# A two-layer cross-attention kernel: VectorE's side work cut into pieces that are put off to later places in its order

## The edit

The order has a new queue `pieces`. `put_off` gives it side work, from which each slot (one call of `hook`, two or four to a layer-0 chunk and one to a layer-1 chunk) places one piece in the order, two slots later at the earliest; `drain` places all that is left ahead of work that needs it. Put off in this way are the low parts of the split weights and inputs, the parts of a value block after its copy out of PSUM, and the combination of a unit's heads (in 3 or 7 pieces, a multiplication or addition of half the columns in each but the first). The fused scores of layer 0 stand in the task list as ten tasks in place of three, the rounding of a projected part and the splitting of the row maxima come one chunk after the copy that they need, and the second rounding three chunks after it in place of two. The instructions are otherwise the same; the combination has more and shorter ones.

```diff
 
+    pieces, slot_no = deque(), [0]
+
+    def put_off(*steps):
+
+        for step in steps:
+            pieces.append((slot_no[0] + 2, step))
+
+    def drain():
+        while pieces:
+            o.add(*pieces.popleft()[1])
+
...
         o.add("split", u, m, key, i)
 
+        def first():
+            o.add("split_hi", u, m, key, i)
+
+        later.append((now[0] + 1, first))
+
         def lower():
             o.add("lower", u, m, key, i)
             done["part"][i % 2] += 1
             o.note[key[0] + "_split", u, m] = tuple(done["part"])
-        later.append((now[0] + 2, lower))
+        later.append((now[0] + (2 if phase(now[0]) == "lead" else 3), lower))
 
     def project_q(u):
...
             o.add("wq_split", u)
+            put_off(*[("wq_split_lo", u, i) for i in range(2)])
 
         def x_loads():
...
             o.add("x_split", u)
+            put_off(*[("x_split_lo", u, i) for i in range(2)])
 
         def q_task(m):
             def go():
+                drain()
                 job = o.open_job("q", u, m)
                 for k in range(NM):
...
             def go():
                 job = o.open_job("v", u, blk)
                 for k in range(NE):
+                    if k == NE - 1:
+                        drain()
                     o.add("v", u, blk, k)
                     if k < NE - 1:
                         yield
+                put_off(("v_hi", u, blk), ("v_rest", u, blk))
                 done["w"] = done["ctx"] = job
                 done["vst"] += 1
...
         def rows_task():
+            if ("neg_parts", g) not in o.nth:
+                settle()
             o.open_job("max_rows", g)
             o.add("max_rows", g)
             rows_done.add(g)
 
         def neg_task():
             o.add("neg", g)
+            later.append((now[0] + 1, lambda: o.add("neg_parts", g)))
             if g < 2:
                 rows_task()
...
 
         def fuse():
+            drain()
             o.add("fuse_root", u)
 
-        def fuse_exp():
-            o.add("fuse_exp", u)
-
-        def fuse_probs():
-            o.add("fuse_probs", u)
+        def fuse_exp(i):
+            def go():
+                o.add("fuse_exp", u, i)
+            return go
+
+        def fuse_probs(i):
+            def go():
+                o.add("fuse_probs", u, i)
+            return go
+
+        def idle():
+            pass
+        fusing = [fuse, idle] + [fuse_exp(i) for i in range(4)] + [idle] + [fuse_probs(i) for i in range(3)]
 
         def probs_rows():
...
             o.note["wo_split", u] = done["wo"]
             o.add("wo_split", u)
+            put_off(*[("wo_split_lo", u, i) for i in range(2)])
         tasks = [w_split]
         if layer == 0:
...
         tasks += [(NM, finish(m)) for m in range(NM)]
-        return [w_loads] + ([fuse, fuse_exp, fuse_probs] if layer == 0 else []) + [Pause(1)], tasks
+        return [w_loads] + (fusing if layer == 0 else []) + [Pause(1)], tasks
 
...
     def turn_head(u, h):
+        if h == 0:
+            drain()
         o.open_job("turn_head", u, h)
...
-        o.add("combine", u)
+        put_off(*[("combine", u, i) for i in range(3 if layer == 0 else 7)])
         if layer == 0:
             add_job(project_q(B + b), due_of(B + b))
...
             later.popleft()[1]()
         slot_no[0] += 1
+        if pieces and pieces[0][0] <= slot_no[0]:
+            o.add(*pieces.popleft()[1])
         for _ in range(limit):
             if not current:
...
             while values_due:
+                if h == 0 or c == 0 and h == 1:
+                    drain()
                 o.add("values", values_due.popleft(), 1)
             low_to(following)
...
                     e.wait_ge(s_free, job[key] + 1)
-                    e.tensor_copy(h[:, 0, :], f).then_inc(s_h0, 1)
+                    e.tensor_copy(part_bf[0:w, i % 2, 0, 0:n], part_f[0:w, i % 2, 0:n]).then_inc(s_h0, 1)
                 elif kind == "lower":
                     _, u, m, key, i = s
...
                         e.wait_ge(s_mem, 6)
                     e.tensor_scalar(f[:, 0:n], bank[bank_of[key]][0:w, 0:n], one[0:w, 0:1], None, ALU.mult).then_inc(s_free, 1)
+                elif kind == "v_hi":
+                    _, u, blk = s
+                    key = ("v", u, blk)
+                    i = v_nth[key]
+                    f = v_f[:, i % 2, :]
                     e.wait_ge(s_free, job[key] + 1)
-                    if layer == 1:
-                        e.tensor_copy(st[:, :, 0:DH], f[:, 0:D].rearrange("p (h d) -> p h d", d=DH)).then_inc(s_v1, 1)
-                        e.tensor_copy(st[:, :, 2 * DH:2 * DH + 1],
-                                      one[0:w, 0:1].rearrange("p (a b) -> p a b", a=1).broadcast_to([w, HEADS, 1])).then_inc(s_v2, 1)
+                    if UNITS[u][0] == 1:
+                        e.tensor_copy(v_stage[:, i % 2, :, 0:DH], f[:, 0:D].rearrange("p (h d) -> p h d", d=DH)).then_inc(s_v1, 1)
+                    else:
+                        v4 = v_pairs[:, i % 2]
...
                     part = row_parts[:, layer, :, 96:96 + 3 * (layer + 1)].rearrange("p r (k i) -> p i k r", i=3)
                     if nth[s] == 0:
                         e.wait_ge(s_mem, 8)
-                    e.wait_ge(s_mx, i0 + 1)
-                    e.tensor_copy(part[:, 0], value).then_inc(s_mx, 1)
-                    e.wait_ge(s_mx, i0 + 2)
-                    e.tensor_tensor(rest, value, part[:, 0], ALU.subtract).then_inc(s_mx, 1)
-                    e.wait_ge(s_mx, i0 + 3)
-                    e.tensor_copy(part[:, 1], rest).then_inc(s_mx, 1)
-                    e.wait_ge(s_mx, i0 + 4)
+                    e.wait_ge(s_mx, nth["neg", g] + 1)
+                    e.tensor_copy(part[:, 0], value).then_inc(s_parts, 1)
+                    e.wait_ge(s_parts, i0 + 1)
+                    e.tensor_tensor(rest, value, part[:, 0], ALU.subtract).then_inc(s_parts, 1)
+                    e.wait_ge(s_parts, i0 + 2)
+                    e.tensor_copy(part[:, 1], rest).then_inc(s_parts, 1)
+                    e.wait_ge(s_parts, i0 + 3)
                     e.tensor_tensor(part[:, 2], rest, part[:, 1], ALU.subtract).then_inc(s_neg, 1)
                 elif kind == "max_rows":
...
                     i0 = comb_base[u]
+                    st = (piece - 1) % ST
+                    half = slice(HEADS * st, HEADS * (st + 1))
                     ho = heads_out[layer][:, :, :, :].rearrange("p s h v -> p (s h) v")
-                    at = attn[:].rearrange("p s h d -> p (s h) d")
+                    at = attn[:].rearrange("p s h d -> p (s h) d")[:, half]
+                    image = ho[:, half, DH:2 * DH] if layer else None
                     rs, rs2 = small[:, layer, :], small[:, 2, :]
-                    if layer == 0:
+                    if piece == 0 and layer == 0:
                         e.wait_ge(s_values, ST * heads0[head_end[u, HEADS - 1] + 1])
+                        e.reciprocal(rs, ho[:, :, SUM_COL[0]]).then_inc(s_comb, 1)
+                        e.tensor_copy(w4.rearrange("p (x n) -> p x n", n=IP), ho[:, :, CTX_COL:CTX_COL + IP]).then_inc(s_comb, 1)
+                    elif piece == 0:
+                        e.wait_ge(s_free, job["turn_head", u, HEADS - 1] + 1)
+                        e.reciprocal(rs, ho[:, :, SUM_COL[1]]).then_inc(s_comb, 1)
+                        e.reciprocal(rs2, ho[:, :, SUM_COL[1] + 1]).then_inc(s_comb, 1)
+                    elif piece <= ST:
+                        e.wait_ge(s_comb, i0 + 1)
+                        e.tensor_tensor(at, ho[:, half, 0:DH], bc(rs[:, half], DH), ALU.mult).then_inc(s_comb, 1)
+                    elif piece <= 2 * ST:
+                        e.wait_ge(s_comb, i0 + 2)
+                        e.tensor_tensor(image, image, bc(rs2[:, half], DH), ALU.mult).then_inc(s_comb, 1)
                     else:
-                        e.wait_ge(s_free, job["turn_head", u, HEADS - 1] + 1)
-                    e.reciprocal(rs, ho[:, :, SUM_COL[layer]]).then_inc(s_comb, 1)
-                    if layer == 0:
-                        e.tensor_copy(w4.rearrange("p (x n) -> p x n", n=IP), ho[:, :, CTX_COL:CTX_COL + IP]).then_inc(s_comb, 1)
-                        e.wait_ge(s_comb, i0 + 1)
-                        e.tensor_tensor(at, ho[:, :, 0:DH], bc(rs, DH), ALU.mult).then_inc(s_comb, 1)
-                    else:
-                        image = ho[:, :, DH:2 * DH]
-                        e.reciprocal(rs2, ho[:, :, SUM_COL[1] + 1]).then_inc(s_comb, 1)
...
-                    for i, (h, f, r) in enumerate(zip(rows_of_chunks(hi.bitcast(F32)), rows_of_chunks(raw), rows_of_chunks(lo))):
-                        e.wait_ge(s_hi[name], 2 * nth_of[s[1]] + i + 1)
-                        e.tensor_tensor(r, f, h, ALU.subtract).then_inc(s_lo[name], 1)
+                elif kind in LOW_SPLITS:
+                    _, u, i = s
+                    name, raw, (hi, lo), nth_of = SPLITS[LOW_SPLITS[kind]]
```

(83 more changed lines are left out.)

60 lines of the change are left out of this document (25 added, 35 removed).

## What the kernel has to compute

```python
# layer 0
q, k_t, v_t = heads(x @ W_q), heads(text @ W_k), heads(text @ W_v)
probs_t = softmax(q k_t / 4)
text_out = probs_t v_t
qsem = l2norm(probs_t text)                     # [b, head, query, 512]
fused = q k_ip / 4 + 0.5 * qsem l2norm(ip)      # 4 columns
ip_out = softmax(fused) * spatial_mask @ v_ip
x = (text_out + ip_out) @ W_out + b_out + x
# layer 1: text is the first 77 tokens, ip the other 947
out = softmax(q k / 4) v + softmax(q k_ip / 4) v_ip
x = out @ Wo.T + bo + x
```

## The kernel as it stood

| | |
|---|---|
| time, median of 3 | 3664.71 us (3664.42 to 3669.52) |
| profiled execution | 3666.47 us, span 3664.7 us |
| TensorE matmuls (PE) | 3466.9 us busy, 95% of the span |
| VectorE (DVE) | 2224.2 us, 61% |
| ScalarE (ACT) | 1737.0 us, 47% |
| GpSimd (POOL) | 1066.1 us, 29% |
| chain that ended last | PE 83%, DVE 13%, issue 2%, DMA 1%, ACT 1% |

### Its profile

How to read it: one execution, slowest core, us unless ns; L and a number is a source line. 1 busy time by engine, 2 the same in 40 slices (tenths; PEclk the granted TensorE clock), 3 DMA queues, 4 the chain that set the end, 5 groups by cost and what they waited for, 6 DMA issues and landing times.

```text
span 3664.7 us, 65992 instructions
## 1 busy us (share of the span) xinstructions
PE 3466.9 (95%) x24976; PEld 2943.8 (80%) x24976; DVE 2224.2 (61%) x5650; ACT 1737.0 (47%) x3821; POOL 1066.1 (29%) x889
## 2 busy tenths in 40 slices
PE   6999999999999999999999999999999999999877
PEld 3888878887888787887888887788788898889655
DVE  5444456656565565665656555666666666666787
ACT  1333333544454454454544445445454555555655
POOL 2111000233332322324333332233423322322344
PEclk8999999999999999999999999999999999999878
DMA  5325523324762232243385232232347422222232
GB/s 166 114 69 66 106 79 86 91 67 102 66 118 59 68 78 76 65 108 90 74 83 102 63 84 63 76 106 66 96 68 81 71 49 58 60 55 48 51 81 48
DMA packets 642895, 289.04 MB, mean 79 GB/s; under 512 B 463282, under 2 KB 597634, under 8 KB 642580
## 3 DMA queue, kind: packets, MB, share of 16 engines
q1 hardware_dynamic: 642580, 284.82, 37.1%
HBM read 205.69 MB, written 79.04 MB: 78 GB/s over the span
## 4 chain that ended last, share of the span: by engine, by line
PE 83%; DVE 13%; issue 2%; DMA 1%; ACT 1%; POOL 0%; SPq 0%; POOLq 0%; DVEq 0%; ACTq 0%
PE acc L927 8%; PE acc L934 8%; PE acc L929 8%; PE acc L930 7%; PE acc L935 7%; PE acc L928 7%; PE score L897 4%; PE score L978 3%; PE spare L978 3%; PE score L899 3%; PE av L965 3%; PE av L969 3%; PE score L1016 2%; DVE prob_lo L1195 2%; PE spare L1016 2%
## 5 line engine op out<-in xcount | busy, mean ns | idle before, releaser
L1122 ACT ACTIVATE prob<-score 128x512 f32<-128x512 f32 x1219 | 729.2, 598 | 1626.6 <-PE score L899 1607.3
L1445 POOL TENSOR_TENSOR prob_lo<-prob,prob_hi 128x512 fp32r<-128x512 f32 x593 | 781.2, 1319 | 1587.0 <-ACT prob_hi L1125 1586.7
L927 PE MATMUL acc<-tok_v,prob_hi 128*128 128x300 f32 x2240 | 905.3, 404 | 1.2 <-POOL tok_lo L1474 0.7
L929 PE MATMUL acc<-tok_lo,prob_hi 128*128 128x256 f32 (+1 forms) x2560 | 763.3, 298 | 0.6 <-POOL tok_lo L1474 0.6
L934 PE MATMUL acc<-tok_v,prob_lo 128*128 128x278 f32 (+1 forms) x2560 | 749.9, 293 | 6.5 <-DVE prob_lo L1195 6.4
L1125 ACT ACTIVATE prob_hi<-score 128x512 fp32r<-128x512 f32 x1219 | 725.4, 595 | 0.0
L930 PE MATMUL acc<-tok_lo,prob_hi 128*128 128x256 f32 (+1 forms) x2560 | 722.1, 282 | 0.0
L935 PE MATMUL acc<-tok_v,prob_lo 128*128 128x256 f32 (+1 forms) x2560 | 720.7, 282 | 0.0
L928 PE MATMUL acc<-tok_v,prob_hi 128*128 128x256 f32 x2240 | 630.3, 281 | 0.0
L1195 DVE TENSOR_TENSOR prob_lo<-prob,prob_hi 128x512 fp32r<-128x512 f32 x687 | 510.6, 743 | 85.5 <-ACT prob_hi L1125 85.2
L929 PEld LDWEIGHTS acc<-tok_lo,prob_hi 128*128 128x128 f32 (+1 forms) x2560 | 487.5, 190 | 8.0 <-issue 4.6
(11 more groups left out here) (317 smaller groups left out, 5228.8 us busy)
## 6 DMA issues: line engine op xcount, KB each, us to landing
k_ring<-k_scr SPq DMA_DIRECT2D x160, 384.0 KB
tok_v<-v_scr SPq DMA_DIRECT2D x160, 176.0 KB, 3.3
v_ring<-v_scr SPq DMA_DIRECT2D x160, 148.5 KB, 3.4
ctx_t<-in_ctxT SPq DMA_DIRECT2D x8, 2048.0 KB, 10.6
q_ring<-q_scr SPq DMA_DIRECT2D x160, 96.0 KB
v_scr<-v_stage SPq DMA_DIRECT2D x32, 440.0 KB, 2.6
k_scr<-part_bf SPq DMA_DIRECT2D x32, 384.0 KB, 2.6
v_scr<-v_stage SPq DMA_DIRECT2D x36, 330.0 KB, 9.8
```

What stands on the lines that cost most here:

```text
L927: e.matmul(out_a[:, 0:SEG + VCOLS], p_hi, tok_v[0:kk, c, seg, v_lo:v_lo + SEG + VCOLS], start=first, stop=False)
L929: e.matmul(out_a[:, t0:t0 + SEG], p_hi, tok_lo[0:kk, c, seg * SEG:(seg + 1) * SEG], start=False, stop=False)
L1122: e.activation(prob[:, es, :], bank_s[:, :], ACT.Exp, scale=SCALE)
L1445: e.tensor_tensor(prob_lo[:, ps, :], prob[:, es, :], prob_hi.bitcast(F32)[:, ps, :], ALU.subtract).then_inc(s_low[1], 1)
```

## Measured

Change in run time: -1.6%.

The changed kernel takes 3609.14 us (median of 4, 3604.82 to 3615.27) against 3666.91 us for the kernel before in the same comparison: ratio 0.9844, 95% interval 0.9826 to 0.9861. That is 57.8 us less. The profiled execution of the changed kernel has a span of 3613.5 us; at 3615.27 us it was the slowest of the four, 6 us above their median, so its stretches add up to less than the 57.8 us.

A forecast was written before the change was run, and what follows sets the result against it. The prediction took TensorE's matmuls to bound the kernel, with waits on in-order VectorE. Its terms, 40 + 6 - 6 = 40 us of 3665, gave 3625 us, range 3595 to 3662 us.

The forecast's parts named there:

- The bound: Woven stretch: TensorE's matmuls busy 2837 of 2930 us, so at most 93 us can be won, nearly all waits on VectorE.
- The woven term, 40 us: Woven stretch: a little under half of the 93 us of TensorE's idle time comes back, 40 us.
- A reduction finds one piece ahead of it.: VectorE's order: large clumps move away, so a reduction finds one piece of 0.9 us or less ahead, where it found several.
- The tail, 6 us less: Tail: TensorE's waits for `prob_lo`, 18.8 us in 11, shrink by a third, 6 us.
- What is given back, 6 us: Drains gathering pieces just ahead of a job, and later stores of value blocks or projections, cost some 6 us.
- The other side: Pieces before reductions make many short waits, tail drains delay the last combination: about 3680 us; slower by over 0.2%: 0.11.

## Afterwards

### Why the prediction was right in its direction and too small, and where its steps failed

The main cause of the 57.8 us gained is shown. VectorE takes its instructions in order, and in the kernel before several of them in a row, belonging to a unit's closing or to a projection, stood ahead of the reductions and copies that TensorE waits for, most of all those that free its banks. Cut into pieces, they let these through: in the stretch that holds both layers' chunks ("woven"), TensorE's waits for VectorE fell from 81.8 to 29.1 us, and the stretch got 67.0 us shorter. With all side work put back into such runs, and TensorE's instructions in the order of the changed kernel, the whole took 3672.8 us (ratio to before 1.0015, 1.0005 to 1.0024) and the 67 us were gone. So TensorE's rearranged background tasks, the rival cause, gain nothing by themselves; whether the pieces would gain as much in TensorE's old order was not run. The closing of a unit (combination, fused scores, low parts of the output weights) is worth 38.5 us of the woven stretch and the projections' side work 40.1 us, each measured by putting it alone back into runs (the whole then took 3642.4 and 3649.8 us against 3609.1).

- **The bound.** The prediction said that at most the idle 93 us of the woven stretch could be won, nearly all of it waits on VectorE. The nature of the waits was right: cut at the two products that bound the stretch, TensorE was idle for 86.8 us before, 81.8 us of it in waits for VectorE, and for 40.3 us after, 29.1 us of it so. The ceiling was not reached, but it is none: of the 67.0 us won, 20.5 us are busy time and not idle time.
- **The woven term, 40 us.** This was the mis-sized step: 46.5 us of idle time came back where 40 us were forecast, and 20.5 us of busy time beside them that had no term. Most of these go with the clock. In the kernel before, 14 stretches of 3.4 us at half clock (1.2 GHz) lie in the woven stretch, 47.8 us together, and each begins at the end of a wait of 1.2 to 2.3 us or within 2.5 us of it; after the change there are five, 17.1 us, every one at a wait of 1.8 to 2.3 us. Waits of TensorE over 1 us fell from 41 to 16. In the one at 1103.6 us of the kernel before 14 matmuls took 3.4 us, where the next 40 took 5 us at full clock: 14 would have taken 1.75 us, so that nine stretches fewer are worth 15 us by estimate. The Trainium skill, "TensorE: Matmul & The Clock Gate", section "HAM oscillation — how this bites in real kernels", prices a time at half clock at half of it; by that rule the 30.7 us less are worth an estimate of 15 us as well. Another part goes with the number of waits: where TensorE does not wait, a product of 256 columns is recorded as 0.28 us long but starts 0.12 us after the one before it, so the records overlap; the last one before a wait is overlapped by none and adds some 0.16 us of busy time. TensorE's waits over 0.2 us fell from 78 to 50, which is 4.5 us by estimate. The estimates of 15 and 4.5 us, both from rows, make up 19.5 of the 20.5 us. Over all eight traces busy time rises roughly with the time at half clock, from 2648.4 us of the woven stretch with 10.2 us at half clock to 2672.0 us with 47.8.
- **"A reduction finds one piece ahead of it."** At the first combination of layer 1 this is so: before, TensorE waited 2.20 us for two reductions that stood behind five instructions of 0.3 to 1.8 us (3.9 us together); after, reductions and `prob_lo` stand between the pieces and TensorE does not wait at all. For closings and projections the runs bear the step out, though a piece can hold two instructions, as the first of this combination does (two reciprocals of 0.4 and 0.3 us). It fails for the third kind, the splitting of the row maxima: with it alone back at its old place the woven stretch changed by 2.7 us and the whole took 3598.6 us, below the changed kernel's 3609.1. Its four instructions of 0.2 to 0.35 us were no obstacle, while TensorE now waits for their result, 15.0 us in 5 waits on one bank name, 10.4 us of them in the tail, against 5.5 us in one wait before.
- **The tail, 6 us less.** This step failed. The waits for `prob_lo` that it counted shrank by more than the forecast third, from 18.8 to 4.9 us, but other waits took their place, 10.4 us of them for the row maxima's parts, and the tail's idle time stayed at 67 us. With those parts back at their old place the `prob_lo` waits in the tail were 17.7 us again, at the same idle time of 67 us: one wait had been exchanged for the other. In the profile the tail is 8.0 us longer, all of it busy time at a lower granted clock (0.80 against 0.83), in an execution that was 6 us above its median. With the closings in runs again in the tail alone the whole took 3603.3 us (0.9829, 0.9814 to 0.9844, against 0.9844, 0.9826 to 0.9861). Over all eight traces the tail's busy time goes from 175.5 us with 68.3 us at half clock to 188.2 us with 101.3 us, and tails with closings in runs (242.1 to 251.6 us) and in pieces (246.1 to 254.8 us) overlap. Whether the pieces lengthen the tail stays open.
- **What is given back, 6 us.** The prediction put this down to the places where the order gathers what is still put off (the drains) and to later stores. What was given back were 11.7 us at the start, and for want of a drain. The low parts of the first weights and inputs, put off, came to stand behind VectorE's constants, one of which waits for a DMA until 21 us; the first matmul waited 23.9 us in place of 9.5. With one drain more, ahead of the constants, the start was 9.4 us shorter and the whole took 3599.6 us (0.9809, 0.9795 to 0.9824). The value blocks' and projections' later stores cost nothing visible: with the projections' side work back in runs the lead grew by 8.3 us.
- **The other side.** Its fear was many short waits in place of few long ones, and about 3680 us. They did not come: TensorE's waits over 0.2 us in the woven stretch fell from 78 to 50.

The predicted range, 3595 to 3662 us, held the 3609.1 us, but partly because errors cancelled against the sum of 40 us: in the profiles the woven stretch gave 27.0 us more than its 40, the start took 5.7 us more than the 6 to be given back, the tail took 8.0 us where 6 were to be won, and the lead gave 3.9 us that had no term. That the sum came within 16 us of the measured time is in part luck.

### What to carry to other kernels

Where the bottleneck engine waits on a half-idle engine that works in order, look in the timeline at what stands ahead of the awaited instruction; cutting that run into pieces between the periodic instructions won 67 us here for 46.5 us of idle time taken away, as some waits of over a microsecond went with a lower clock. Put off long runs first, and test short chains whose result is soon needed by themselves: here the one such chain was probably better left in place. And force out what is pending ahead of any instruction that waits for a DMA, the setup of constants above all.

### What the runs showed of the hardware

**Short waits and the clock.** A wait of TensorE of 1.2 to 2.3 us in an otherwise full stretch went with 3.4 us at 1.2 GHz in 14 places of the kernel before. Most such waits passed without one (41 waits of over 1 us against 14 such stretches), so it is a risk and not a price per wait.

**VectorE instructions held up by GpSimd.** `prob_lo` on VectorE reads two tensors in SBUF and takes 0.68 us in the median, but 57 of the 687 took 0.8 us or more before the change and 22 after it. One of them, and GpSimd at the same time, in the kernel before:

```profile
1395.67 1.48 DVE L1195 TENSOR_TENSOR prob_lo<-prob,prob_hi 128x512 fp32r<-128x512 f32 x1
1395.33 1.28 POOL L1445 TENSOR_TENSOR prob_lo<-prob,prob_hi 128x512 fp32r<-128x512 f32 x1 [0.52 <-ACT prob_hi L1125]
```

GpSimd ends at 1396.61 us, VectorE at 1397.15 us, 0.54 us later; all 79 long ones in both traces end 0.543 to 0.553 us after the end of a GpSimd instruction that was running when they began. The Trainium skill, "SBUF — State Buffer", section "Who interferes with whom", has it that a VectorE instruction with two inputs in SBUF contends with a GpSimd instruction that reads SBUF, and that the later one is blocked until the first ends. The traces agree for these 79, while 20 more overlapped by over 0.15 us and took less than 0.8 us all the same. The combination's first multiplication of the kernel before is the same sight: 1.76 us from 1099.55 us on, while a `prob_lo` of GpSimd ran until 1100.63 us. Alone, in the tail, the same multiplication took 0.76 us, so about 1.0 us of that run of 3.9 us is such a delay.

The delays make single runs longer, but their sum is not the cause of the gain. Counting every VectorE `TENSOR_TENSOR` of the woven stretch that overlaps a GpSimd instruction and takes over 0.1 us longer than the fastest tenth of its kind, the delays are 68 us before and 63 us after the change, while the stretch got 67.0 us shorter. With the closings in runs again they are 59 us, and the stretch was 38.5 us longer than in the changed kernel. With the projections' side work in runs they are 76 us, and those of `prob_lo` 26.2 us as before the change, against 8.9 us after it: how much of that run's 40.1 us comes by way of these delays is not shown.
